# Row scaling of x in place on ScalarE, and one VectorE subtraction per chunk, in a graph-and-expert layer on eight cores

## What was changed

ScalarE scales each row block of a chunk in place in the landing buffer, waits for these, and then copies the whole chunk to the high part in one instruction. VectorE makes the low part of the whole chunk in one `tensor_tensor` subtraction in place of one `scalar_tensor_tensor` per block. `xn_hi_ready` and `xn_lo_ready` count chunks instead of blocks, and the waits on them are changed to match.

```diff
             def load_x(k):
                 over = chunks_to_free(FIRST_UNIT[k + 1])
                 if over:
-                    sp.wait_ge(xn_lo_ready, FIRST_UNIT[over])
+                    sp.wait_ge(xn_lo_ready, over)
...
-                    sp.wait_ge(xn_lo_ready, FIRST_UNIT[chunks_to_free(J + (q + 1) * STEP // D)])
+                    sp.wait_ge(xn_lo_ready, chunks_to_free(J + (q + 1) * STEP // D))
...
                 for j in range(b.start, b.stop):
                     c, row = divmod(j - b.start, ROW_PAIR)
-                    nc.scalar.activation(xn_hi[:, j, 0:D], x_chunk(k)[:, c, row, :], ACT.Copy, scale=rstd0[:, j:j + 1]
-                                         ).then_inc(xn_hi_ready, 1)
+                    part = x_chunk(k)[:, c, row, :]
+                    nc.scalar.activation(part, part, ACT.Copy, scale=rstd0[:, j:j + 1]).then_inc(x_scaled, 1)
+                act.wait_ge(x_scaled, b.stop)
+                nc.scalar.activation(x_rows(xn_hi, k), x_chunk(k), ACT.Copy).then_inc(xn_hi_ready, 1)
...
             def low_x(k):
-                b = blocks_of(k)
-                for j in range(b.start, b.stop):
-                    c, row = divmod(j - b.start, ROW_PAIR)
-                    dve.wait_ge(xn_hi_ready, j + 1)
-                    nc.vector.scalar_tensor_tensor(xn_lo[:, j, :], x_chunk(k)[:, c, row, :], rstd0[:, j:j + 1],
-                                                   xn_hi[:, j, 0:D].bitcast(F32), ALU.mult, ALU.subtract
-                                                   ).then_inc(xn_lo_ready, 1)
+                dve.wait_ge(xn_hi_ready, k + 1)
+                nc.vector.tensor_tensor(x_rows(xn_lo, k), x_chunk(k), x_rows(xn_hi, k).bitcast(F32), ALU.subtract
+                                        ).then_inc(xn_lo_ready, 1)
...
-                    pe.wait_ge(xn_lo_ready, FIRST_UNIT[s + 1])
+                    pe.wait_ge(xn_lo_ready, s + 1)
```

More of the change, by code:

```diff
@@ L235, in build_program @@
         dev0_step = sem("dev0_step")
+        x_scaled = sem("x_scaled")
         own_summed = sem("own_summed")
```

## What the kernel has to compute

```python
x = x + gnn(layernorm(x), adj)
x = x + ffn(layernorm(x))

def gnn(cur, a):
    mask = a > 0
    head = mask / max(sqrt(sum(mask * mask, -1)), 1e-12)
    inc = a + head
    return (inc @ cur) / sum(inc, -1)

def ffn(x):          # 8 experts of 256 x 256
    gates = softmax(x @ W_gate + b_gate) - 0.25 * sigmoid(x @ W_thr + b_thr)
    w = gates where gates >= 0, else 0; w = w / sum(w)
    return sum over e of w[e] * (x @ W_exp[e] + b_exp[e])
```

## Where the time went without the edit

| | |
|---|---|
| time, median of 3 runs | 119.65 us (119.32 to 119.94) |
| profiled execution: its own time | 120.11 us |
| span in the profile, slowest core (core 3) | 118.6 us |
| spans of the eight cores | 115.8 to 118.6 us |
| busy: TensorE matmul | 108.4 us (91%) |
| busy: VectorE | 91.8 us (77%) |
| busy: ScalarE | 50.7 us (43%) |
| busy: GpSimd | 35.8 us (30%) |
| loaded and stored by DMA | 15.92 MB |

### Profiler output for the unedited kernel

The page is one execution under the profiler, slowest core; times in us unless marked ns, Lnnn a source line. Parts: engine busy times, 40 slices in busy tenths (PEclk is TensorE's granted clock), DMA queues, the critical chain, the costliest instruction groups (busy, mean ns, idle before and its releaser), DMA issues.

```text
span 118.6 us, 2437 instructions; the slowest of 8 cores (115.8 to 118.6 us)
## 1 busy us (share of the span) xinstructions
PE 108.4 (91%) x777; PEld 98.3 (83%) x777; DVE 91.8 (77%) x184; ACT 50.7 (43%) x104; POOL 35.8 (30%) x51
## 2 busy tenths in 40 slices
PE   3992999995999999999979799999999999999980
PEld 1342999995999999999979699989898899878870
DVE  1419999999989999875776799699994573576782
ACT  4027666665625993658489603610340011101200
POOL 5233676796334097003060500004500200010000
PEclk9999589999999999999999999999999999999999
DMA  2999996968799999999500000000000002000101
GB/s 51 195 266 295 319 282 209 268 137 282 151 289 298 298 276 222 383 326 388 217 17 0 6 0 0 0 6 0 0 0 0 0 3 94 0 0 0 47 0 44
DMA packets 6061, 15.92 MB, mean 134 GB/s; under 512 B 1048, under 2 KB 1560, under 8 KB 6048
## 3 DMA queue, kind: packets, MB, share of 16 engines
q1 hardware_dynamic: 6048, 15.76, 44.9%
HBM read 15.23 MB, written 0.52 MB: 133 GB/s over the span
## 4 chain that ended last, share of the span: by engine, by line
PE 50%; DMA 21%; DVE 9%; issue 8%; ACT 5%; POOL 3%; SPq 1%; DVEq 0%; ACTq 0%; POOLq 0%
PE bank L975 17%; DMA adj_in<-adj_shared 11%; DMA adj_in<-adj_late 9%; PE bank L913 7%; PE bank L915 7%; PE bank L914 7%; PE bank L917 4%; PE bank L918 4%; DVE xn_lo L634 3%; PE bank L972 3%; DVE adj_lo L649 2%; POOL rstd L421 1%; ACT adj_hi L476 1%; DVE stats L627 1%; ACT w_hi L513 1%
## 5 line engine op out<-in xcount | busy, mean ns | idle before, releaser
L913 PE MATMUL bank<-xn_hi,adj_hi 128*128 128x258 f32 x128 | 37.4, 292 | 3.4 <-DVE xn_lo L634 3.4
L915 PE MATMUL bank<-xn_hi,adj_lo 128*128 128x258 f32 x128 | 36.5, 285 | 0.0
L914 PE MATMUL bank<-xn_lo,adj_hi 128*128 128x256 f32 x128 | 36.4, 284 | 0.0
L913 PEld LDWEIGHTS bank<-xn_hi,adj_hi 128*128 128x128 f32 x128 | 24.7, 193 | 4.5 <-issue 4.1
L918 PE MATMUL bank<-xn_lo,mask 128*128 128x256 f32 x96 | 27.5, 286 | 0.0
L917 PE MATMUL bank<-xn_hi,mask 128*128 128x258 f32 x96 | 27.5, 286 | 0.0
L476 ACT ACTIVATE adj_hi<-adj_in 128x1024 fp32r<-128x1024 f32 (+1 forms) x19 | 17.5, 919 | 21.5 <-DMA adj_in<-adj_shared 13.4
L914 PEld LDWEIGHTS bank<-xn_lo,adj_hi 128*128 128x128 f32 x128 | 24.7, 193 | 0.3
L915 PEld LDWEIGHTS bank<-xn_hi,adj_lo 128*128 128x128 f32 x128 | 24.6, 193 | 0.0
L649 DVE TENSOR_TENSOR adj_lo<-adj_in,adj_hi 128x1024 fp32r<-128x1024 f32 (+1 forms) x19 | 20.4, 1073 | 2.6 <-ACT adj_hi L476 2.5
L918 PEld LDWEIGHTS bank<-xn_lo,mask 128*128 128x128 f32 x96 | 18.5, 193 | 0.0
(11 more groups left out here) (86 smaller groups left out, 127.1 us busy)
## 6 DMA issues: line engine op xcount, KB each, us to landing
adj_in<-adj_late SPq DMA_DIRECT2D x8, 512.0 KB, 13.0
x_in<-x_all SPq DMA_DIRECT2D x5, 512.0 KB, 6.2
adj_in<-adj_shared SPq DMA_DIRECT2D x5, 512.0 KB, 7.0
x_in<-w_exp SPq DMA_DIRECT2D x4, 512.0 KB, 13.7
x_in<-x_all SPq DMA_DIRECT2D x6, 256.0 KB, 6.6
adj_in<-adj_shared SPq DMA_DIRECT2D x6, 256.0 KB, 8.0
x<-x_own SPq DMA_DIRECT2D x1, 512.0 KB, 10.8
out<-x SPq DMA_DIRECT2D x4, 128.0 KB, 1.9
```

Of the source, the lines that this page charges most:

```text
L913: nc.tensor.matmul(agg[g][:, 0:DX], a_hi, x_hi, start=start, stop=False)
L914: nc.tensor.matmul(agg[g][:, 0:D], a_hi, x_lo, start=False, stop=False)
L915: mm = nc.tensor.matmul(agg[g][:, 0:DX], a_lo, x_hi, start=False, stop=stop)
```

## Timing with the edit

Run time went down by 0.65%.

The kernel with the change takes 119.13 us as the median of 17 runs (117.89 to 119.91), beside 119.71 us for the kernel before in its 17 runs on the same chip (119.32 to 120.47). The ratio is 0.9935, 95% interval 0.9911 to 0.9959: faster by 0.65%.

A forecast was written before the change was run, and what follows sets the result against it. TensorE runs without a gap from about 28 us, so the prediction took an earlier start of that stretch as the possible gain there. Roughly half of 0.9 us reaches the end: 119.65 - 0.45 = 119.2 us, range 117.7 to 121.0.

The forecast's parts named there:

- VectorE is about 1.5 us shorter up to TensorE's longer wait: Shared chunks: one subtraction saves 0.43 us per four-block chunk, about 0.2 us for each of six two-block chunks.
- TensorE's longer wait, 2.2 us on the profiled core: Shared chunks: longer of TensorE's two waits for the low part of x, 3.4 us in all.
- TensorE leaves that wait 0.9 us earlier: At the longer wait: of some 1.5 us, part goes back through the first low part and the loads of x.
- The late load of adj is released at about its old time: First late step, 46.70 us: ScalarE starts perhaps 0.7 us earlier, ends 1.5 us later; VectorE had waited longer there.
- only half of the 0.9 us reaches the end: End of the kernel: roughly half the gain ahead arrives, taken as 0.45 us, because the late load is not earlier.
- The chain of waits: Waits running through the late adj load of 11.22 us, released by VectorE's subtraction for the first late step at 46.70 us.
- The strongest way to the other side: Late load: ScalarE's 2.2 us less VectorE's 0.8 us in hand; end 1.4 us later, 121.0 us; slower by over 0.5%: 0.30.

The follow-up runs named there:

- ScalarE's half alone: Against the kernel before: ScalarE scales x in place and copies it chunk by chunk, VectorE keeps its old block-by-block instruction; 120.49 us, ratio 1.0037.
- VectorE's half alone: Against the kernel before: VectorE makes one subtraction per chunk, from unscaled x, while ScalarE writes scaled row blocks straight to the high part; 118.87 us, ratio 0.9896.

## Looking back

### Why the prediction was right, and which step of it failed

The main cause of the gain is VectorE's pace. VectorE makes a mask, a low part of adj, row statistics and a low part of x for each chunk without a pause, and TensorE waits for it at the first four-block chunk, the seventh. One subtraction over a four-block chunk took 1.20 us where four scalings and subtractions took 1.65 us, and 0.67 us where two took 0.87 us. The distance from the first to the seventh low part fell from 17.3 us to 15.9 us at best and 16.3 us in the middle. With VectorE's old instruction put back, under the new ScalarE part, it was 17.3 to 18.3 us again and the gain was gone: 120.49 us, a ratio to the kernel before of 1.0037 (0.9997 to 1.0078). With VectorE's new instruction under the old ScalarE part the ratio was 0.9896 (0.9838 to 0.9955). With only the last four chunks changed the kernel took 119.97 us, and with the first nine changed 118.69 us, beside 119.69 us for the kernel before.

*VectorE is about 1.5 us shorter up to TensorE's longer wait.* Right. The best cores show 1.4 us, and the two durations were forecast from the subtraction of adj, 1.22 us against 1.20 us measured. The Trainium skill, page "VectorE: DVE Perf Modes", section "The TRN2 errata — SBUF-src ops pay a fixed extra latency per instruction", says that a small operation pays a fixed cost each time and a large one pays it once. The trace agrees: 1.20 us for one operation on 1024 elements, 1.65 us for four on 256, though here the operation changed too, from a scaling with subtraction to a subtraction.

*TensorE's longer wait, 2.2 us on the profiled core, is the one that ends near 28 us, where TensorE's unbroken stretch begins.* This reading was wrong. The 2.2 us were the wait for the first chunk, which ended at 11.2 us and which the change doesn't shorten. The wait that ended near 28 us, for the seventh chunk, was 1.3 us on that core and 1.9 us on five others. The forecast took no harm from it, by luck, since what it added up was VectorE's work as far as the seventh chunk.

*TensorE leaves that wait 0.9 us earlier, since part is given back at the start and by the loads.* Right in size: the distance is 1.0 us shorter on the middle core, and the seventh low part ends 1.2 us earlier. Nothing was given back at the start, where the first low part ends at 10.6 us before and 10.5 us after. It went to loads, on the five cores where one of the early chunks landed later than VectorE could take it.

*The late load of adj is released at about its old time.* Right: over the cores, the low part of the first late step ends at 47.7 us before and 47.4 us after, as medians. ScalarE's copies took up what VectorE had won by then: with VectorE's new instruction and without the copies it ended at 45.3 us.

*So only half of the 0.9 us reaches the end, because the late load is not earlier.* This step failed. The forecast of 119.2 us met 119.13 us, but by another way, and that closeness is luck. With the new form in the first nine chunks and the old one in the last two, the low part that releases the late load ended at 45.6 us, 1.8 us earlier than with the full change, and the ratio was the same, 0.9938 beside 0.9935. The chain of waits that it leaned on was that of one core, on which the signs of a late step landed last. From the end of the seventh low part to the end of the span, the middle core took 89.3 us before and 88.7 us after. Among the cores at full clock there, six before and eight after, it was 88.8 and 88.7 us. The middle core gave nothing back; over all runs it gained 1.25 us, 117.0 to 115.75 us. The rest was lost between the middle core and the slowest one, which gained 0.7 us, 118.1 to 117.4 us. In the profiled execution the slowest core was the one whose tenth adj load landed at 37.85 us; behind it stand split, scaling, copy and subtraction, 5.3 us until the low part is ready at 43.1 us. Before, on a core with a late tenth load, the same way took 4.3 us (37.0 to 41.4 us). With 1.75 MB of weight loads left out the gain of the change was 1.4 us, 119.84 to 118.42 us. That fits late loads holding the slowest core, but it does not show how much: the intervals overlap.

*The prediction had no term for the clock.* Behind the wait for the seventh chunk, 1.9 us long, TensorE ran at a granted clock of 0.5 to 0.6 for about 4 us on two of eight cores before, with 25 matmuls where 38 fit. Over the profiles of the four kernels that keep the old pace in the first seven chunks it is 13 of 32 cores; over the four with the new pace, whose wait there is 1.5 us at most, it is none of 32. All 13 had waited 1.9 us, but 15 other cores waited as long and kept the full clock. With only the last four chunks changed the cores that show it took 117.1 to 118.5 us and the others 115.7 us. From the end of the seventh low part to the end, the 13 cores took 89.7 us and the 19 others with the old pace 88.3 us, as medians, so by this estimate the stretch costs a core about 1.4 us. Over all runs the mean clock of a core was below 0.99, by this stretch or the early one, on 90 of 200 cores before and on 30 of 128 with the change. So part of the gain is a lowered clock that comes less often. It isn't all: in the profile of the kernel before, the slowest core, 118.6 us, had its full clock there and lost 1.6 us of TensorE's time between 60 and 68 us, and the next, 118.5 us, had the lowered one. How the gain of the slowest core divides between the earlier start and the clock wasn't separated, and nothing was run that changed the wait alone, so that the wait brings the clock down is not shown. The Trainium skill, page "TensorE: Matmul & The Clock Gate", section "What's actually happening", gives the clock two levels, half and full. The trace agrees: the stretch from 31 to 33 us on core 0 before has 0.50, which is 1.2 GHz of 2.4.

*The strongest way to the other side: ScalarE's 2.2 us pass whole into the late load, and the end comes 1.4 us later.* It did not come. In the middle of the cores the late load was released no later than before, and with the change TensorE was busy for all of the 16 us from 29 to 45 us on seven of eight cores, so ScalarE's extra passes fitted beside it. Even with VectorE's old pace they cost 0.4%, and the interval still holds no cost (ratio 0.9997 to 1.0078). Changing the last four chunks alone cost 0.3% (ratio 1.0002 to 1.0057), with six cores of its profile at a lowered clock.

### What to carry to other kernels

Where one engine feeds another chunk by chunk, compare the producer's pace with the consumer's up to the chunk whose size changes: a saving there counts until the consumer's own pace takes over, and no further. Work may be moved to an engine with idle time even if it makes that engine do more, but every dependent pass that is added lengthens the way from a late load to its consumer (here from 4.3 to 5.3 us), and with eight cores the one with the late load can set the time. Before scaling a gain by the chain of waits, look at more cores than the slowest: the chain of one core need not be that of the kernel. And look up in the timeline at which chunk a long wait stands, since a list of totals doesn't say it.

### What the hardware showed that was not expected

GpSimd was busy for 31.0 us in place of 35.8 us, though none of its instructions changed. Its power on four columns took 1.16 us after and 1.86 us before, while the step ahead of it on four columns went the other way, from 0.29 to 0.74 us. The groups by form, GpSimd up to 50 us, of the kernel after, and of the kernel with ScalarE's half alone, where VectorE has its old instruction:

```profile
L422 POOL TENSOR_TENSOR rstd<-rstd,minus_half 128x4 f32<-128x4 f32 x5 | 5.8, 1163 | 0.7
```

```profile
L422 POOL TENSOR_TENSOR rstd<-rstd,minus_half 128x4 f32<-128x4 f32 x5 | 9.4, 1876 | 0.7
```

With VectorE's half alone it took 1.26 us, so it follows VectorE's form or timing, not ScalarE's. With it went ScalarE's waits for the reciprocal deviations, 3.4 us before on the profiled core and none after. The Trainium skill, "GPSIMD Engine Reference", section "1. Specifications", says that GpSimd shares its SBUF interfaces with VectorE and contends with VectorE instructions that have two SBUF inputs. Both VectorE forms here have two tensor inputs and so would contend alike by that rule, but the trace shows 1.86 us beside one and 1.16 us beside the other. What in the old form made the difference wasn't tried.
